# One 132-column product for the values and the node logits of the third layer

## The edit

The weights `wval` and the four columns of `w_att` are put side by side in `wva` (132 columns). One product per batch gives values and node logits. Three batches' results (396 columns) go to bank 6, the fourth's 132 to the bank that held the node logits. ScalarE copies both to `H`, whose rows now have 132 columns a batch; the node logits of each half are copied from there to `node_att`, and the value gather reads 128 of each 132 columns. The four 4-column products and their semaphore are gone.

```diff
+VA = D + HEADS
-        w_att = sb("w_att", HEADS)
+        wva = sb("wva", VA)
+        vals_nodes = H[:, 0:B * VA].rearrange("p (b x) -> p b x", x=VA)
...
-                    v.tensor_scalar(w_att[:, :], hot[:, 0:HEADS], SLOPE / (1.0 - SLOPE), None, ALU.mult
+                    link(v.tensor_copy(wva[:, 0:D], m("wval")))
+                    v.tensor_scalar(wva[:, D:VA], hot[:, 0:HEADS], SLOPE / (1.0 - SLOPE), None, ALU.mult
...
# ScalarE
-                    if g >= 2:
-                        act.wait_ge(g2["node"], g - 1)
                     a.activation(feed[g % 2][:, :], bank[4][:, :], ACT.Copy).then_inc(g2["tr_copied"], 1)
...
-                    a.activation(group(V2, g), bank[6][:, :], ACT.Copy).then_inc(g2["v_copied"], 1)
+                    at_ = g * TPG * VA
+                    a.activation(H[:, at_:at_ + 3 * VA], bank[6][:, 0:3 * VA], ACT.Copy)
+                    a.activation(H[:, at_ + 3 * VA:at_ + 4 * VA], bank[node_bank(g)][:, 0:VA], ACT.Copy
+                                 ).then_inc(g2["v_copied"], 1)
...
-                    for first, last in NODE_SETS:
-                        if g == last:
-                            cols = slice(first * TPG * HEADS, (last + 1) * TPG * HEADS)
-                            act.wait_ge(g2["node"], g + 1)
-                            a.activation(node_att[:, cols], bank[node_bank(g)][:, cols], ACT.Copy
-                                         ).then_inc(g2["node_copied"], 1)
+                    if g % HALF == HALF - 1:
+                        act.wait_ge(g2["v_copied"], g + 1)
+                        b = (g + 1 - HALF) * TPG
+                        a.activation(node_att[:, b * HEADS:b * HEADS + N].rearrange("p (b h) -> p b h", h=HEADS),
+                                     vals_nodes[:, b:b + HALF * TPG, D:VA], ACT.Copy).then_inc(g2["node_copied"], 1)
...
# TensorE
-                    for k in range(TPG):
-                        xt = feed[g % 2][:, k * N:(k + 1) * N]
-                        t.matmul(bank[5][:, k * D:(k + 1) * D], xt, m("wlin"), start=True, stop=True)
-                        ins = t.matmul(bank[6][:, k * D:(k + 1) * D], xt, m("wval"), start=True, stop=True)
-                    ins.then_inc(g2["proj"], 1)
-                if t_ - L2A - 3 in range(G):
-                    g = t_ - L2A - 3
                     if g == 0:
                         pe.wait_ge(f1["hid_relu"], G)
                         pe.wait_ge(g2["weights"], 1)
...
-                    for k, b in enumerate(rows(g)):
-                        ins = t.matmul(bank[node_bank(g)][:, b * HEADS:(b + 1) * HEADS], feed[g % 2][:, k * N:(k + 1) * N], w_att[:, :],
-                                       start=True, stop=True)
-                    ins.then_inc(g2["node"], 1)
+                    for k in range(TPG):
+                        xt = feed[g % 2][:, k * N:(k + 1) * N]
+                        t.matmul(bank[5][:, k * D:(k + 1) * D], xt, m("wlin"), start=True, stop=True)
+                        ins = t.matmul(bank[6][:, k * VA:(k + 1) * VA] if k < 3 else bank[node_bank(g)][:, 0:VA],
+                                       xt, wva[:, :], start=True, stop=True)
+                    ins.then_inc(g2["proj"], 1)
+                if t_ - L2A - 3 in range(G):
+                    g = t_ - L2A - 3
                     pe.wait_ge(g2["q_copied"], g + 1)
...
-                        pe.wait_ge(g2["node_copied"], 1 + 2 * k)
+                        pe.wait_ge(g2["node_copied"], k + 1)
...
-                        pe.wait_ge(g2["node_copied"], 2)
+                        pe.wait_ge(g2["v_copied"], NODE_SETS[1][1] + 1)
...
-                        ins = t.matmul(bank[v0 + k][:, :], dst_hot[:, k * N:(k + 1) * N], group(V2, g),
+                        ins = t.matmul(bank[v0 + k][:, :].rearrange("p (b d) -> p b d", d=D), dst_hot[:, k * N:(k + 1) * N],
+                                       vals_nodes[:, g * TPG:(g + 1) * TPG, 0:D],
                                        start=True, stop=True)
```

More of the change, by code:

```diff
@@ L256, in build @@
         f1 = stage_sems("l1", "w_sum w_centred turned turned_copied lin lin_copied ready u normed normed_pool hid hid_relu val val_copied res added")
-        g2 = stage_sems("l2a", "normed tr tr_copied proj q_copied v_copied gath weights node node_copied relu logit")
+        g2 = stage_sems("l2a", "normed tr tr_copied proj q_copied v_copied gath weights node_copied relu logit")
         x2 = stage_sems("softmax", "rows read exp_in exp attn turned copied")
```

## The computation

```python
Xq = (H @ W_lin.T).reshape(bt, n, h, dh)
Xv = (H @ W_val.T).reshape(bt, n, h, dh)
e = jnp.einsum('behd,hd->beh', jax.nn.leaky_relu(Xq[:, src] + Xq[:, dst], 0.2), a)
e = e + jnp.log(A0[src, dst] + EPS)[None, :, None]
...  # softmax of e over the edges with the same src: attn
Vt = Xv[:, dst].transpose(1, 0, 2, 3)
Y = jax.ops.segment_sum(attn[..., None] * Vt, src, num_segments=n)
return Y.reshape(bt, n, d) @ W_out.T
```

## Baseline

| | |
|---|---|
| time, median of 3 | 1165.77 us |
| the profiled execution's own time | 1166.94 us |
| its span | 1165.2 us |
| PE busy | 1012.7 us (87%) |
| PEld (weight load) busy | 745.5 us (64%) |
| DVE busy | 875.6 us (75%) |
| ACT busy | 614.6 us (53%) |
| stage with the change | about 607 to 704 us of the span |
| 632 to 657 us: PE, DVE, ACT busy | 25.00, 17.66, 13.48 us of 25.00 |

### Profiler output for the unedited kernel

One profiled execution on the slowest core, in us unless ns is written; L12 is line 12 of the kernel. 1 busy time (PEld: TensorE's weight loads), 2 busy tenths in 40 slices (PEclk: granted clock), 3 DMA queues, 4 the chain that ended last, 5 costly groups with the idle time before them and its releaser, 6 DMA issues.

```text
span 1165.2 us, 17681 instructions
## 1 busy us (share of the span) xinstructions
PE 1012.7 (87%) x4508; PEld 745.5 (64%) x4508; DVE 875.6 (75%) x3822; ACT 614.6 (53%) x1939; POOL 254.4 (22%) x808
## 2 busy tenths in 40 slices
PE   4888777777777977787999989989999999999996
PEld 3666666666666543366977767778644446668885
DVE  6999988888888999999586768776454445555776
ACT  2333333333333897966874541126696555556555
POOL 6444444444444101010200000000000000000496
PEclk9999999999999997989999999999999999999998
DMA  5000000000000000001000000000000000000013
GB/s 175 1 1 2 2 1 2 1 1 1 2 1 1 1 1 1 0 2 73 1 2 1 1 1 1 1 1 2 1 1 1 0 1 1 0 1 1 6 50 90
DMA packets 11668, 12.48 MB, mean 11 GB/s; under 512 B 688, under 2 KB 9136, under 8 KB 11312
## 3 DMA queue, kind: packets, MB, share of 16 engines
q1 hardware_dynamic: 11568, 11.37, 3.2%
HBM read 7.17 MB, written 4.19 MB: 10 GB/s over the span
## 4 chain that ended last, share of the span: by engine, by line
PE 51%; DVE 36%; issue 6%; ACT 5%; POOL 1%; DVEq 1%; ACTq 0%; POOLq 0%
PE bank L2065 14%; PE bank L2073 9%; PE bank L1674 6%; DVE RT L582 4%; DVE sm L582 4%; ACT OT L1617 2%; DVE sm L779 2%; PE bank L1975 2%; PE bank L1963 2%; PE bank L1927 2%; DVE scr L577 2%; PE bank L2010 1%; PE bank L1865 1%; PE bank L1999 1%; PE bank L1875 1%
## 5 line engine op out<-in xcount | busy, mean ns | idle before, releaser
L1674 PE MATMUL bank<-RT 128*128 128x128 f32 (+62 forms) x504 | 173.0, 441 | 76.8 <-DVE RT L582 74.1
L1674 PEld LDWEIGHTS bank<-RT 128*128 128x128 f32 x504 | 126.7, 311 | 125.5 <-DVE RT L582 123.3
L2065 PE MATMUL bank<-H,wih_sb 128*128 128x256 f32 (+2 forms) x624 | 203.0, 474 | 2.1 <-ACT OT L1617 2.1
L1617 ACT ACTIVATE OT<-bank,bsum 128x256 f32<-128x256 f32 (+2 forms) x312 | 150.5, 565 | 92.9 <-PE bank L2073 77.6
L2065 PEld LDWEIGHTS bank<-H,wih_sb 128*128 128x128 f32 x624 | 117.4, 190 | 79.1 <-issue 48.9
L1393 ACT ACTIVATE colw<-buf,mt 128x1 f32<-128x1 f32 x126 | 37.2, 295 | 176.8 <-POOL mt L451 176.8
L520 POOL TENSOR_TENSOR lnt<-stx 128x16 f32<-128x16 f32 x3 | 1.0, 334 | 535.8 <-DVE stx L1309 535.8
L2073 PE MATMUL bank<-OT,whh_sb 128*128 128x256 f32 (+2 forms) x384 | 113.8, 439 | 3.7 <-DVE OT L1298 3.7
L2073 PEld LDWEIGHTS bank<-OT,whh_sb 128*128 128x128 f32 x384 | 72.0, 190 | 39.0 <-issue 13.6
L1674 PE MATMUL bank<-RT,buf 128*128 128x127 f32 (+62 forms) x252 | 84.8, 434 | 0.7 <-DVE buf L582 0.6
L1286 DVE TENSOR_TENSOR OT<-OT 128x256 f32<-128x256 f32 (+2 forms) x48 | 23.7, 495 | 73.4 <-ACT OT L1617 73.4
(11 more groups left out here) (523 smaller groups left out, 2419.8 us busy)
## 6 DMA issues: line engine op xcount, KB each, us to landing
out<-X SPq DMA_DIRECT2D x16, 256.0 KB, 2.4
wih_sb<-wih SPq DMA_DIRECT2D x1, 1024.0 KB, 6.2
whh_sb<-whh SPq DMA_DIRECT2D x1, 1024.0 KB, 8.2
mat<-mats SPq DMA_DIRECT2D x1, 704.0 KB, 4.8
adj_sb<-adj SPq DMA_DIRECT2D x1, 64.0 KB, 1.9
adjT_sb<-adj_t SPq DMA_DIRECT2D x1, 64.0 KB, 2.1
X<-x SPq DMA_DIRECT2D x4, 0.5 KB, 10.7
col<-cols SPq DMA_DIRECT2D x1, 23.0 KB, 1.8
```

The lines of the kernel that those rows point to most:

```text
L1617: ins = a.activation(cut(to, w), cut(gate_bank(w, h, j), w), GATE_FN[j], bias=bsum[:, 4 * (w - 1) + j:4 * (w - 1) + j + 1])
L1674: return t.matmul(dst, column.to_broadcast([N, N]), sel, start=True, stop=True)
L2065: ins = t.matmul(cut(gate_bank(w, h, j), w), wih_sb[:, w - 1, j * D:(j + 1) * D], x_in, start=(w < SKIPS or i == 0 or j in (0, 2)), stop=( ...
```

## Expected

TensorE was taken to set the steady pace, then a two-group loop after the change. Gains of 2.8, 2.4, 0.4 and 1.5 us, less 0.4 and 0.3, made 6.4 us: 1159.4 us, range 1156.5 to 1162.8 us.

## On the chip

Run time went down by 0.62%.

The changed kernel takes 1158.75 us (median of 4 runs, 1156.6 to 1159.75) beside 1165.74 us before (1165.54 to 1165.8). The ratio is 0.9938 with a 95% interval of 0.9923 to 0.9952: 7.0 us faster by the medians. The profiled execution took 1159.3 us, its span is 1157.6 us, against 1165.2 us before.

The account below looks back on a forecast made before the run.

Parts of the forecast that it names:

- A 4-column product costs nearly what a 128-column one does: TensorE, per row group: 0.20 against 0.22 us in the chain; removing four narrow products takes 0.79 us off.
- four more columns cost next to nothing: Product with wval on TensorE: folding in the node logits' columns adds 0.03 us for the four products of a group.
- a loop over two groups: Steady part: gather, ReLU, multiply, reduce, normalise, next turn but one; 9.0 us, so 4.5 us a group, not 4.05.
- The six steady groups: Steady part of the changed stage: 0.4 us gained each, the first 0.8, together 2.8 us.
- Three serial stretches: Start-up and the two stretches around the first softmax: 0.79 us gained each, together 2.4 us.
- The group whose step also holds the softmax's product: Step that also holds the first softmax's product: 0.4 us gained.
- the last two groups: End of the stage, where these groups share TensorE with the next stage: 1.5 us gained.
- ScalarE would pay 0.4 us in the chain: One 605 ns eviction becomes two, about 0.5 and 0.29 us, +0.2 us; twice in the chain, so 0.4 us lost.
- the wider products: The wval products with the node-logit columns added, on TensorE: 0.3 us lost in the sum.
- The feared slow value gather: Reading rows of 132 with gaps: 64 matmuls a quarter slower would cost 9.5 us, near 1169 us; chance of slower 0.04.

## Looking back

### Why the prediction was right

**The main cause.** Four 4-column products per row group stood on TensorE where TensorE set the pace. By the starts of their weight loads each held TensorE for 0.22 us, as long as a 128-column product, so the four took 0.89 us a group; the chain of waits shows 0.79 us at the products and 0.10 us at the gather behind them (1.82 us in place of 1.72). With the change they are gone, and the kernel takes 1158.75 us in place of 1165.74. Over 16 groups this is 14.2 us, of which 7.65 us reached the end of the stage; the rest went to waits for other engines and, in one stretch, to the clock. With four such products of constants put back into the changed kernel, which nobody waits for, the time was the old one again (1167.2 us, ratio to before 1.0001, 0.9992 to 1.0011). With the products kept and only moved a step earlier, so that the copy that had waited for them was free, the kernel took 1165.52 us (0.9987 of before) and the steady groups, those in the middle of the stage, stayed at 4.88 us. So it was TensorE's time, not the wait.

**A 4-column product costs nearly what a 128-column one does, and four more columns cost next to nothing: right.** The prediction counted a narrow product at 0.20 us against 0.22. By the weight loads the two cost the same, 0.22 us: the trace records each float32 product as two loads of 190 to 192 ns that overlap, and one load starts 0.11 us after the other whether 4 or 128 columns follow. So the term was 0.10 us a group too small. The 132-column product takes 0.23 us where the 128-column one took 0.22. The Trainium skill, "TensorE: Matmul & The Clock Gate", section "LDWEIGHTS (loading the stationary operand)", lets the time of a load go by the columns of the stationary operand and not by its rows; an estimate by its formula is 107 ns for 128 columns. The trace agrees with that in the pace of the loads (0.11 us), not in the length recorded for one (190 to 192 ns); no run here has a stationary operand of fewer columns.

**The steady groups would not get the whole 0.89 us, since a loop over two groups takes over: right, a little too dear.** The loop runs from a gather over ReLU, multiply, reduce and normalise to the next turn but one. It was put at 9.0 us for two groups; it measured 8.88, mostly because the gather in it became 0.10 us shorter, which the sum left at 1.82 us. The six steady groups gave 0.79 + 2.68 = 3.47 us where 2.8 was forecast: the five after the first went from 4.87 us each to 4.34, as two loops of 8.88 us and one step of 3.95. With VectorE normalising seven groups one step earlier, every steady group took 3.95 us and the kernel 1155.0 us (ratio 0.9895), which shows that it was this loop, and not ScalarE's copies.

**Three serial stretches would give 0.79 us each: right for two, wrong for one.** The start-up gave 0.81 us, and the stretch from group 11's multiply to the first value gather 0.89. The stretch of the first softmax gave -0.07. TensorE, done earlier, idled there for 3.3 us in place of 2.4, and its clock then stayed at 1.2 GHz for 6.8 us in place of 3.4. With three 512-column products of constants put into that gap, the clock stayed at 2.4 GHz through the next group and the stretch was 1.0 us shorter. The prediction had no term for the clock.

**The group whose step also holds the softmax's product (0.4 forecast) gave 0.78; the last two groups (1.5) gave 1.77.** No loop held these: each got the 0.89 us nearly whole. The step of a last group went from 6.11 to 5.22 us.

**ScalarE would pay 0.4 us in the chain, by a dearer copy at two places of it: too much.** The two evictions did take 781 ns in place of 605, but in the first place, the start-up, this took 0.08 us of the chain, and in the second, after the first softmax, the chain no longer passes through them.

**Sum.** The stage gained 7.65 us in the traces where 6.4 was forecast. 0.7 us were lost behind it, most of it at the start of layer four, where the clock was at 0.50 for 6.8 us in place of 3.4; that code is not touched. The mechanism was foreseen, but that the total came so near (7.0 us by the medians) is partly luck. The steady groups, the softmax's group and the last two gave 1.3 us more than forecast, and the 0.7 us set aside for ScalarE and the wider products hardly showed; against that, the serial stretches gave 0.8 us less, since that of the first softmax gave nothing, and 0.7 us was lost behind the stage. The feared slow value gather did not come: 592 ns a matmul with gaps of four columns, as without.

### What to carry to other kernels

Products with a handful of columns on a stationary operand that TensorE loads anyway are best put into the columns of a neighbour: here each cost as much as a 128-column product (0.22 us, the pace of its weight loads), and as four more columns 0.01 us. Before counting such a gain by the number of groups, look for the wait that is nearly as long as the pace setter: here the weight load of each turn already waited for VectorE's normalise, and that loop kept on average 0.4 us of the 0.9 of each steady group but the first until the normalise was moved a step ahead. A faster engine that waits earlier can also lose clock: read the granted clock around every gap that grows.

### What the runs showed of the hardware that was not expected

- A gather of two 512-column products behind 4-column products took 1.82 us in the chain, in three kernels, and behind 132-column products 1.72 us. The weight loads account for it: the eight of the narrow products take 0.90 us (641.94 to 642.84), as long as eight of 128-column products, while the chain puts 0.79 us on the narrow products; the remaining 0.10 us falls on the gather.
- After idle gaps of 2.4 to 3.3 us TensorE's granted clock went from 1.00 to 0.50, from 2.4 to 1.2 GHz, and stayed there for 3.4 us in the kernel before and 6.8 us in the changed one, although TensorE was fully busy in nearly all of that time. In the stretch of the first softmax the six traces fall into two groups: a gap of 2.4 to 2.8 us came with 3.4 us of low clock in four kernels, one of 3.3 us with 6.8 us in two (the changed kernel, and the one that normalises ahead). The rows show no third level over a whole low stretch. The Trainium skill, "TensorE: Matmul & The Clock Gate", Part 1, gives the same two levels as the states of a core's clock gate. The changed kernel's own times spread by 3.2 us, and its fastest run (1156.6 us) had the highest mean clock, 0.981, its slowest (1159.75 us) the lowest, 0.976; that the clock makes this spread was not tested.
- Filling a gap kept the clock up there and moved the fall to the next gap, 2.8 us long. Turn, projections and gather took 7.3 us at the low clock, against 4.2 us by the rows at the full clock; of these 3.1 us, 1.0 us came back.
